# A 64-group transformer layer: the four-group loop replaced by straight code for every group

## The diff under test

The loop is replaced by a Python loop, which writes one step after another into the program of each engine, with a constant group number in each. The order of the work, the buffers and the semaphores are the same.

```diff
-UNROLL = 4
...
             step(3, 2, 1, 0)
-            for a in range(3, 3 + (groups - 5) % UNROLL):
+            for a in range(3, groups - 2):
                 step(a + 1, a, a - 1, a - 2)
-            with eng.Fori(0, (groups - 5) // UNROLL) as r:
-                for k in range(UNROLL):
-                    a = r * UNROLL + (3 + (groups - 5) % UNROLL + k)
-                    step(a + 1, a, a - 1, a - 2)
             step(groups - 1, groups - 2, groups - 3, groups - 4)
```

## What the kernel has to compute

```python
# embedding: the whole table (50257 x 256) sets one 8-bit scale
wmin, wmax = weight.min(), weight.max()
scale = (wmax - wmin) / 255.0
zero_point = -128.0 - wmin / scale
deq = (clip(round(weight / scale + zero_point), -128, 127) - zero_point) * scale
h = layernorm(deq[input_ids] + BASE_PE) * gamma + beta
# attention, 16 heads of 16, causal
z = layernorm(h)
q, k, v = (z @ W.T + b for each of Wq, Wk, Wv)
attn = softmax(where(mask, q @ k.T / 4, -10000)) + 1e-9
h = h + (attn @ v) @ Wo.T + bo
# mixture of experts: 8 experts of width 128, the best 6 count, and a shared one of width 256
x = layernorm(h)
w, idx = top_k(softmax(x @ router_w), 6)
y = sum over idx of w * ((silu(x @ w_gate[e]) * (x @ w_up[e])) @ w_down[e])
return h + y + (silu(x @ ws_gate) * (x @ ws_up)) @ ws_down
```

## Where the time went without the edit

| what | value |
|---|---|
| time, median of 3 runs | 3309.23 us (3305.65 to 3310.52) |
| time of the profiled execution | 3311.83 us |
| its span, instructions | 3310.0 us, 79176 |
| TensorE matmul (PE) busy | 2937.8 us, 89% |
| TensorE weight load (PEld) busy | 2623.9 us, 79% |
| VectorE (DVE) busy | 2552.2 us, 77% |
| ScalarE (ACT) busy | 1789.9 us, 54% |
| GpSimd (POOL) busy | 1450.1 us, 44% |
| chain that ended last | PE 80%, DVE 9%, issue 6%, ACT 3% |
| instruction queues of the DMA | 3.75 MB and 1.76 MB |
| mean granted TensorE clock | 0.988 |

### One profiled run, no edit

The page is one execution under the profiler, slowest core; times in us unless marked ns, Lnnn a source line. Parts: engine busy times, 40 slices in busy tenths (PEclk is TensorE's granted clock), DMA queues, the critical chain, the costliest instruction groups (busy, mean ns, idle before and its releaser), DMA issues.

```text
span 3310.0 us, 79176 instructions
## 1 busy us (share of the span) xinstructions
PE 2937.8 (89%) x25216; PEld 2623.9 (79%) x25216; DVE 2552.2 (77%) x5948; ACT 1789.9 (54%) x6982; POOL 1450.1 (44%) x1941
## 2 busy tenths in 40 slices
PE   0006999999999999999999999999999999999998
PEld 0005888888888888888888888888888888888887
DVE  8986777777778777877878787777877787787874
ACT  1004665555556565656556555556656565555654
POOL 3002544444444444544444444444444454444443
PEclk9999999999999999999999999999999999999999
DMA  9751111101110111111101110111011111110110
GB/s 300 236 164 23 24 27 24 27 18 27 24 27 21 24 24 27 22 24 24 27 21 24 24 27 18 27 25 27 21 24 24 26 22 24 24 27 21 24 21 11
DMA packets 115868, 130.37 MB, mean 39 GB/s; under 512 B 13408, under 2 KB 103776, under 8 KB 115424
## 3 DMA queue, kind: packets, MB, share of 16 engines
q1 hardware_dynamic: 99488, 101.84, 13.6%
q0 software_dynamic: 6144, 16.79, 1.8%
q10 hardware_dynamic: 9792, 6.24, 0.7%
HBM read 74.48 MB, written 16.78 MB: 28 GB/s over the span
## 4 chain that ended last, share of the span: by engine, by line
PE 80%; DVE 9%; issue 6%; ACT 3%; DMA 1%; POOL 1%; DVEq 0%; SPq 0%; POOLq 0%; ACTq 0%
PE b_g L854 9%; PE b_g L856 8%; PE b_g L855 8%; PE b_pt L887 6%; PE b_s L856 5%; PE b_s L855 5%; PE b_s L854 5%; PE b_y L854 5%; PE b_y L855 4%; PE b_ct L902 4%; PE b_y L856 4%; PE b_s L873 3%; DVE lows L569 3%; PE b_m L1021 2%; PE b_ct L1002 1%
## 5 line engine op out<-in xcount | busy, mean ns | idle before, releaser
L457 ACT ACTIVATE early<-b_s,nm 128x128 f32<-128x128 f32 x2048 | 725.5, 367 | 343.1 <-DVE nm L651 335.5
L376 POOL TENSOR_TENSOR hh_lo<-late,hh_hi 128x256 fp32r<-128x256 f32 x640 | 476.4, 744 | 675.6 <-ACT hh_hi L470 669.6
L854 PE MATMUL b_g<-z2T_hi,gu_w_hi 128*128 128x256 f32 x2560 | 763.5, 298 | 0.0
L856 PE MATMUL b_g<-z2T_hi,gu_w_lo 128*128 128x256 f32 x2560 | 718.7, 281 | 0.0
L855 PE MATMUL b_g<-z2T_lo,gu_w_hi 128*128 128x256 f32 x2560 | 715.8, 280 | 0.0
L372 POOL TENSOR_TENSOR late<-late 128x256 f32<-128x256 f32 x512 | 388.9, 760 | 662.1 <-ACT late L537 313.1
L695 DVE SCALAR_TENSOR_TENSOR late<-late,b_g 128x256 f32<-128x256 f32 x640 | 267.7, 418 | 381.0 <-ACT late L545 380.9
L854 PEld LDWEIGHTS b_g<-z2T_hi,gu_w_hi 128*128 128x128 f32 x2560 | 487.6, 190 | 29.4 <-issue 24.8
L855 PEld LDWEIGHTS b_g<-z2T_lo,gu_w_hi 128*128 128x128 f32 x2560 | 487.8, 191 | 0.0
L856 PEld LDWEIGHTS b_g<-z2T_hi,gu_w_lo 128*128 128x128 f32 x2560 | 486.4, 190 | 0.0
L457 ACT ACTIVATION_READ_ACCUMULATOR early<-b_s,nm 128x1 f32 x2048 | 416.0, 203 | 0.0
(11 more groups left out here) (150 smaller groups left out, 7255.2 us busy)
## 6 DMA issues: line engine op xcount, KB each, us to landing
early<-in_table SPq DMA_DIRECT2D x58, 866.5 KB, 4.4
kbd<-early SPq DMA_DIRECT2D x512, 64.0 KB, 2.5
out<-late SPq DMA_DIRECT2D x64, 256.0 KB, 2.1
late<-in_table,gi POOLq DMA_INDIRECT x128, 2.9
late<-in_down ACTq DMA_DIRECT2D x1, 1024.0 KB, 11.1
late<-in_gate ACTq DMA_DIRECT2D x2, 512.0 KB, 9.6
late<-in_up ACTq DMA_DIRECT2D x2, 512.0 KB, 9.9
late<-in_wq ACTq DMA_DIRECT2D x1, 256.0 KB, 5.7
```

What stands on the lines that cost most here:

```text
L376: pool.tensor_tensor(hh[1][:, u % HBUF, :], hw[:, u % 2, :], hh[0][:, u % HBUF, :].bitcast(F32), ALU.subtract).then_inc(h_lo, 1)
L457: act.activation(pr[:, q % PRS, j, :], b_s[q % 2][:, SEQ * j:SEQ * j + SEQ], ACT.Exp, bias=nm[:, q, j:j + 1], accum_out=sm[:, s, hd:hd + 1 ...
L854: pe.matmul(dst, lhs[0], rhs[0], start=start, stop=False, **kw)
L856: return pe.matmul(dst, lhs[1], rhs[0], start=False, stop=stop, **kw)
```

## On the chip

Run time went down by 2.3%.

The kernel with straight code took 3233.8 us (median of four runs, 3232.7 to 3235.7) against 3309.9 us of the kernel before (four runs, 3305.7 to 3311.7). The ratio is 0.977 with a 95% interval of 0.976 to 0.979: 76 us faster, 3 us above the predicted 3231. The profiled execution took 3232.8 us, its span is 3231.0 us (79.0 less than before), and it executed 72,589 instructions, 6,587 fewer. The mean granted clock of TensorE rose from 0.988 to 0.997.

What follows compares the result with a forecast made beforehand. TensorE was taken to set the pace, its stops at the loop's jumps being removable. 56 groups at 45.8 us make 2564.8 us instead of 2642.3, 77.5 us off 3309.2: about 3231 us predicted, between 3222 and 3248.

Steps and rivals of the forecast that it cites:

- the time, by the pace: The 56 looped groups: at straight code's 45.8 us each, 2564.8 us instead of 2642.3, 77.5 us less.
- TensorE's 13 stops (43.9 us): At the loop's 13 jumps back: TensorE's idle time that the profile puts down to nothing, claimed to go.
- nothing but TensorE's own stops can lengthen a group much: Steady-state groups: TensorE's matmuls fill 45.23 of 45.70 us, VectorE only 36.53, so only TensorE's stops matter.
- the group read: The group across one jump back, after a 3.99 us stop: 52.20 us, 6.50 more than its neighbour, clock 0.93.
- the 2.5 us of slow clock: Group across a jump: the part of its extra 6.50 us put down to TensorE's lower clock after the stop.
- register work costs TensorE nothing: Loop body: register arithmetic for the waits goes too, but by the two paces saves TensorE no time.
- a fetch of straight code that falls behind: Rival, each of 56 groups: a fetch stop of some 6.5 us, 364 us in all, about 3595 us; slower: 0.04.

## Review

### Why the prediction was right in its time and half right in its reason

**Main cause: the jump back over four groups lands on code that the engine no longer holds, and both TensorE and VectorE stop until it is fetched again.** Four measurements show it, against 3309.9 us of the kernel before. With straight code for all engines, without the 13 jumps, the kernel took 3233.8 us. With a loop of 28 groups in two turns, one jump and all the register work left, it took 3238.2 us. With 58 jumps over a single group it took 3265.8 us, with no stop of TensorE before its first matmul of the turn, and from 450 to 3150 us four packets of code were fetched in all. With 64 jumps over one matmul in TensorE's otherwise straight program it took 3234.3 us. So the count of jumps does not set the cost, and neither do the waits' registers: how far back the jump goes does. That VectorE is concerned as well as TensorE is shown by the loop of four groups in VectorE's program alone: 3285.1 us.

The DMA queues of the kernel before fit that. Around the stop that ends at 1091.34 us, and around one that ends at 901.99, these rows show the code fetched (queue: packets, MB, share of 16 engines); the first two are from 1086.15 to 1091.29 us and the last two from 898.45 to 901.94:

```profile
q8 instruction: 2, 0.03, 4.1%
q14 instruction: 2, 0.02, 1.1%
...
q8 instruction: 1, 0.02, 2.0%
q14 instruction: 2, 0.02, 1.3%
```

Queue q8 is TensorE's: it fetched 229 packets in all where TensorE looped over four groups (230 where it alone did), 201 in the straight kernel, 201 with VectorE alone looping, and 19 in the loop of one group. Queue q14 serves other engines, VectorE among them: it fetched 161 packets in the straight kernel and with TensorE alone looping, 201 with VectorE alone looping, and 18 in the loop of one group. One thing these rows leave open: TensorE's packets begin up to 0.6 us before the idle time that the profile shows (from 1087.35 and from 899.65 us), and their transfer is over 2.4 and 1.8 us before that time ends. What fills that rest no trace shows, so the fetch as the reason rests on the comparison of the loops, with these rows in agreement.

The Trainium skill, page Runtime: NRT & Kernel Launch, section Instruction fetch mechanics, says that an engine reads its code ahead in order, and that a taken branch to code outside the two pages that it holds stalls until that page is fetched. This case's runs agree that such a jump stalls: stops of 2.1 to 4.0 us over four groups of code, none over one. Two pages do not fit TensorE here, if a page is one of its packets of 16 KB: the code of one group, some 51 KB by the estimate at the end, was held.

Point by point:

- *Right: the time, by the pace.* The forecast took straight code for as fast as a group inside the loop, 45.8 us, and so 2564.8 us for the 56 groups; they took 2565.4. The 77.5 us forecast as saved (3309.2 less 77.5 is 3231.7, written as 3231) became 76 us of the measured time. This sum takes away whatever the loop cost over that pace, whichever engine caused it, so the time came out right although the reason was incomplete.
- *Right: TensorE's 13 stops (43.9 us) go, and so does the slow clock behind them.* In straight code none is left, and the granted clock is 1.00 in all of the 56 groups. With TensorE alone looping the kernel took 3293.5 us, 60 us above straight code: 44.6 us of stops and about 15 us at the lower clock. In one such group the stop was 2.1 us, the granted clock of the whole group 0.97, and the group 3.6 us longer.
- *Wrong: that nothing but TensorE's own stops can lengthen a group much.* VectorE has 36 us of work in a group of 45.7, which looks like 9 us to spare. But with VectorE alone looping, the kernel took 3285.1 us, 51 us more than straight code, with TensorE's program written out: VectorE stopped 13 times for 2.7 us (34.6 us in all). The stop comes just before the first row maxima of a group, and the exponentials, transposes and the next scores wait for those; the group with the jump is 2.7 us longer and the one behind it 0.7.
- *Right for the group read, not for all: the 2.5 us of slow clock.* In the kernel before, the granted clock of that group stayed at the lower level for 5.2 us behind the stop, which costs about half of that. But its 52.2 us are among the longest of the 13 groups across a jump, which took 51.1 on average (49.5 to 52.2). With TensorE alone looping, no such stretch was longer than 3.4 us, and the slow clock came to about 15 us in all, 1.2 per jump. The other 16 us of the 76 come with the jumps of the other engines. Some 9 of them (13 x 0.7) stand in the trace of the kernel before as groups that are late behind a jump: 46.45 us, as with VectorE alone looping (46.52), against 45.75 with TensorE alone. The row of one such group of the kernel before:

```profile
core 0: us, PE busy (x) PEld busy (x) DVE busy (x) ACT busy (x) POOL busy (x), PEclk, DMA share, GB/s
1136.20:1182.65 46.45, 45.37 (x396) 40.51 (x395) 36.51 (x93) 27.76 (x109) 22.43 (x31) 1.00 0.12 23
```

- *The two costs overlap.* TensorE's jumps alone cost 60 us and VectorE's alone 51 us, 111 together, but the whole loop cost 76. The engines jump at the same place in the order of the work, and the two packets of q14 inside TensorE's stop fit a stop side by side; that is a reading of the sum, not a row. In the kernel before, no row names a stop of VectorE: its idle time before the row maxima is put down to TensorE (71.0 us), and it is as long with TensorE alone looping (78.5). Straight code for TensorE only gave 22 us (3286.9 against 3309), for all other engines only 16 (3293.5).
- *Right: register work costs TensorE nothing.* The loop of 28 groups executes 78,624 instructions, against 72,589 of straight code, and is 4.4 us slower, with one jump in it.
- *Did not come: a fetch of straight code that falls behind.* The straight kernel fetched 201 + 161 packets of code in all, and none of the idle time before its matmuls is without a releaser; its groups run at 45.8 us on average and the full clock. So no stop per group came, and none of the 364 us that the prediction priced it at.

What stays open: a turn of the loop begins about 0.5 us late also where no code is fetched (46.30 against 45.75 us per group in the loop of one group). Where VectorE alone loops, groups after the start of a turn are late too (46.5 us), and not where TensorE alone does (45.7), which points to VectorE; whether the beginning of a turn there is register work or something else was not tried.

### What to carry to other kernels

Where a hardware loop's body is long, look in the waits for idle time that nothing explains, as often as the loop jumps back; make the body short enough to be held, or write the steps out, on every engine that feeds the critical one: here changing TensorE alone kept 53 of the 76 us. An engine's idle share does not show what a stop costs: ask what waits for the work that stands right behind it. And where several engines stop at the same place, the trace of one hides the other, so a gain may need both.

### What the runs showed of the hardware that was not expected

- The length of a TensorE stop follows the number of code packets fetched around it. Of the 13 stops in the kernel before, the four with one packet of q8 were 2.1 to 2.6 us long, and the nine with two were 3.6 to 4.0 us.
- A stop of 2.1 us was followed by TensorE's lower clock: in the kernel with TensorE alone looping, matmuls that had followed each other after 0.11 us did so after 0.21 us, from 1.4 to some 4.9 us behind the stop's end. Twelve of the 13 stops there were followed so; behind one of 2.19 us the granted clock stayed at 1.00, and its group took 48.1 us instead of 45.7.
- Straight code of 64 groups costs TensorE 3.29 MB of fetched code, some 51 KB per group (estimated as 3.29 MB / 64), with no stop for want of code. The loop of one group was held and that of four, by the same estimate 206 KB, was not; two groups were not tried.
